# TensorE's order of z, w1/w2 products and folds, and an opening that waits for less, in a Mamba block with a ternary FFN

### What is the reference?

```python
x = _layernorm(x + _L0_attn_ref(x, ...), axis=-1)   # a Mamba block
x = _layernorm(x + _L0_ffn_ref(x, ...), axis=-1)    # a gated FFN with ternary weights
...
xz = jnp.einsum('bld,ed->ble', hidden_states, in_proj_w)
x, z = (xz[..., :d_inner], xz[..., d_inner:])        # d_inner = 512
xc = conv(x, 4 taps) + conv_b;  u = xc * jax.nn.sigmoid(xc)
x_dbl = jnp.einsum('bld,ed->ble', u, x_proj_w)       # 64 + 16 + 16 columns: dt, B, C
delta = jax.nn.softplus(jnp.einsum('blr,dr->bld', dt_lo, dt_proj_w) + dt_proj_b)
def step(h, inp):                                    # 2048 steps, n = 16 states
    d_t, u_t, b_t, c_t = inp
    dA = jnp.exp(d_t[..., None] * A)
    h = dA * h + (d_t * u_t)[..., None] * b_t[:, None, :]
    y_t = jnp.einsum('bdn,bn->bd', h, c_t)
    return (h, y_t)
y = (ys + u * D_param) * (z * jax.nn.sigmoid(z));  out = einsum(y, out_proj_w)
...
h = silu(x @ w1.T * s1) * (x @ w2.T * s2)            # 256 -> 1024
h = gelu(h @ h1.T * sh1);  h = gelu(h @ h2.T * sh2);  out = h @ w3.T * s3
```

### What was edited?

In TensorE's program the fold of a step stands one slot earlier (FOLD_AFTER 9 in place of 10), in the same slot as a spread of B and ahead of it; VectorE's gate keeps its slot. The z products are pulled apart (slots 24 to 37 in place of 26 to 33) and one w1/w2 product moves from slot 38 to 26. In the opening, `w_in` and `xT` are loaded first, `w_in` has a semaphore of its own, TensorE's and ScalarE's first x products no longer wait for the other weights and the constants (they wait for those behind the x products), and ScalarE takes the exponential of `a_neg` after them. The first four w1/w2 blocks are loaded in slot 62 in place of slot 40 of the pass that comes before the first tile; its scans start in slot 44.

```diff
-Z_SLOTS = range(26, 26 + KI * KM)
+Z_SLOTS = (24, 25, 27, 29, 31, 33, 35, 37)
...
-FOLD_AFTER = 10
-GATE_AFTER = GC - JC + FOLD_AFTER + 1
+FOLD_AFTER = 9
+GATE_AFTER = GC - JC + FOLD_AFTER + 2
...
-AB_PLACES = ((23, 0), (25, 0), (28, 2), (30, 2), (32, 2), (34, 2), (36, 2), (38, 1), (40, 1), (41, 0), (44, 2), (46, 2),
+AB_PLACES = ((23, 0), (25, 0), (26, 2), (28, 2), (30, 2), (32, 2), (34, 2), (36, 2), (40, 1), (41, 0), (44, 2), (46, 2),
              (48, 2), (50, 2), (52, 2), (60, 2))
...
-W12_FIRST = 40
+W12_FIRST = 62
...
-        WEIGHTS = 12
+        WEIGHTS = 11
...
+            sp.dma_start(w_in[:], in_wT.rearrange("(k p) e -> p k e", p=P)).then_inc(w_in_in, 16)
+            load_xT(OPENING)
             for dst, src in (
-                (w_in[:], in_wT.rearrange("(k p) e -> p k e", p=P)),
...
-            load_xT(OPENING)
...
         def _(pe):
-            pe.wait_ge(weights_in, 16 * WEIGHTS)
-            pe.wait_ge(consts, 2)
+            pe.wait_ge(w_in_in, 16)
...
-                    pe.wait_ge(ab_sb, ab_done(tile_before(t), (7, 15, 16)[c - 1]))
+                    pe.wait_ge(ab_sb, ab_done(tile_before(t), (8, 15, 16)[c - 1]))
...
-                    elif e in (7, 9):
-                        pe.wait_ge(z_sb, nxt.count(KI, 3 if e == 7 else 4))
+                    elif e in (8, 9):
+                        pe.wait_ge(z_sb, nxt.count(KI, e - 5))
...
             for i in range(X_SLOTS[0], X_SLOTS[-1] + 1):
                 early(OPENING, i)
+            pe.wait_ge(weights_in, 16 * WEIGHTS)
+            pe.wait_ge(consts, 1)
...
         def _(act):
-            act.wait_ge(weights_in, 16 * WEIGHTS)
             act.preload_act_table_set(EXP_LN)
-            act.activation(a_neg[:], a_neg[:], ACT.Exp).then_inc(a_exp, 1)
-            act.wait_ge(consts, 2)
...
             for i in range(X_SLOTS[0], X_SLOTS[-1] + 2):
                 early(OPENING, i)
+            act.wait_ge(weights_in, 16 * WEIGHTS)
+            act.activation(a_neg[:], a_neg[:], ACT.Exp).then_inc(a_exp, 1)
+            act.wait_ge(consts, 2)
```

More of the change, by code:

```diff
@@ L293, in mamba_stage @@
         p_mm, p_dt, p_b, p_y, decays = bank[0:2], bank[2], bank[3], bank[4], bank[5:8]
-        weights_in = sem("weights_in")
+        w_in_in, weights_in = sem("w_in_in"), sem("weights_in")
         zeroed = sem("zeroed")
@@ L401, in _, with load_xT @@
         def _(sp):
+            def load_xT(t):
+                sp.dma_start(xT_sb[:], xT[t.b, :, t.tt * NT:(t.tt + 1) * NT]
+                             .rearrange("(k p) t -> p k t", p=P)).then_inc(xT_in, 16)
+            sp.dma_start(w_in[:], in_wT.rearrange("(k p) e -> p k e", p=P)).then_inc(w_in_in, 16)
+            load_xT(OPENING)
             for dst, src in (
-                (w_in[:], in_wT.rearrange("(k p) e -> p k e", p=P)),
                 (w_xp[:], xp_wT.rearrange("(k p) e -> p k e", p=P)),
@@ L416, in _ @@
                 sp.dma_start(dst, src).then_inc(weights_in, 16)
-            def load_xT(t):
-                sp.dma_start(xT_sb[:], xT[t.b, :, t.tt * NT:(t.tt + 1) * NT]
-                             .rearrange("(k p) t -> p k t", p=P)).then_inc(xT_in, 16)
             def copies(t, c):
```

### Where does the old version spend its time?

One profiled execution on the slowest core, in us unless ns is written; L12 is line 12 of the kernel. 1 busy time (PEld: TensorE's weight loads), 2 busy tenths in 40 slices (PEclk: granted clock), 3 DMA queues, 4 the chain that ended last, 5 costly groups with the idle time before them and its releaser, 6 DMA issues. The chain is left out here.

```text
span 3077.0 us, 40971 instructions
## 1 busy us (share of the span) xinstructions
PE 2754.1 (90%) x11540; PEld 1625.5 (53%) x11540; DVE 2304.9 (75%) x2650; ACT 2038.6 (66%) x3600; POOL 1703.3 (55%) x839
## 2 busy tenths in 40 slices
PE   5788988998898898888898886889999999999997
PEld 1243343343343343343343332678888888888886
DVE  5999999999999999999999999344444444444442
ACT  3778878777877877877877877555555455555442
POOL 3799898898988888988988988300000000000000
PEclk8799999899999999989989987999999999999999
DMA  7466566466476465475475466543222222222210
GB/s 256 105 178 168 135 175 170 122 188 164 124 192 157 129 195 149 135 195 143 139 198 140 141 189 195 198 147 95 69 75 89 68 82 84 80 68 89 75 42 15
DMA packets 239645, 412.04 MB, mean 134 GB/s; under 512 B 23264, under 2 KB 63456, under 8 KB 239456
## 3 DMA queue, kind: packets, MB, share of 16 engines
q1 hardware_dynamic: 175680, 297.67, 35.5%
q10 hardware_dynamic: 63776, 112.22, 11.2%
HBM read 285.55 MB, written 124.26 MB: 133 GB/s over the span
## 5 line engine op out<-in xcount | busy, mean ns | idle before, releaser
L1283 DVE TENSOR_TENSOR_SCAN h<-bank,state,db 128x512 f32<-128x512 f32 x1024 | 1246.0, 1263 | 69.9 <-POOL db L1154 48.7
L1143 POOL TENSOR_TENSOR hc<-h,c_rows 128x1024 f32<-128x1024 f32 x512 | 1200.8, 2374 | 170.7 <-PE bank L660 134.5
L918 ACT ACTIVATE bank<-d_bc,a_neg 128x512 f32<-128x512 f32 x1024 | 693.6, 685 | 204.0 <-DVE h L1283 173.7
L1624 ACT ACTIVATE hring<-s_bank,sc 128x512 f32<-128x512 f32 x248 | 170.4, 687 | 488.6 <-PE s_bank L1557 488.2
L1557 PE MATMUL s_bank<-mid,h_r 128*128 128x512 f32 x2048 | 468.7, 390 | 4.6 <-DVEq L1651 4.6
L1267 DVE TENSOR_TENSOR db<-bank,du_bc 128x2048 f32<-128x2048 f32 x192 | 434.4, 2262 | 6.7 <-issue 6.7
L1557 PEld LDWEIGHTS s_bank<-mid,h_r 128*128 128x128 f32 x2048 | 385.5, 188 | 85.5 <-ACTq L1595 5.0
L732 PE MATMUL bank<-x_t,w 128*128 128x512 f32 x1088 | 372.3, 469 | 39.2 <-ACT ab L995 39.1
L633 PE MATMUL bank<-bc,w_spread 64*128 64x512 f32 x272 | 145.7, 547 | 201.6 <-DVE db L1267 199.9
L660 PE MATMUL bank<-hc,fold_w 128*32 128x512 f32 x2048 | 308.4, 678 | 5.5 <-DVE uz L1307 5.3
L732 PEld LDWEIGHTS bank<-x_t,w 128*128 128x128 f32 x1088 | 207.8, 204 | 190.9 <-issue 101.7
(11 more groups left out here) (147 smaller groups left out, 3740.5 us busy)
## 6 DMA issues: line engine op xcount, KB each, us to landing
ab<-ab ACTq DMA_DIRECT2D x272, 256.0 KB, 3.5
du_bc<-du_rows SPq DMA_DIRECT2D x256, 256.0 KB, 4.8
d_bc<-d_rows SPq DMA_DIRECT2D x256, 256.0 KB, 7.9
s_abr<-ab SPq DMA_DIRECT2D x120, 512.0 KB, 3.9
w<-w ACTq DMA_DIRECT2D x136, 256.0 KB, 3.1
d_rows<-sp_r SPq DMA_DIRECT2D x64, 256.0 KB, 2.6
du_rows<-sp_w SPq DMA_DIRECT2D x64, 256.0 KB, 2.2
x<-res SPq DMA_DIRECT2D x17, 512.0 KB, 8.8
```

The lines of the kernel that those rows point to most:

```text
L918: act.activation(decays[DECAY_BANK[g]][:], d_bc[c % 2][:, j, :], ACT.Exp, scale=a_neg[:, g:g + 1]).then_inc(decay, 1)
L1143: pool.tensor_tensor(hc[:, k % HCSTEPS, at:at + HG], h[:, H_SLOT[k], at:at + HG], c_rows[:, q, :].unsqueeze(1).broadcast_to([P, HG, NT]), ...
L1283: dve.tensor_tensor_scan(h[:, H_SLOT[k], j, :], decays[DECAY_BANK[g]][:], db[:, k % DBSTEPS, j, :], state[:, g:g + 1], ALU.mult, ALU.add). ...
L1624: act.activation(hring[c % RING][:], p_h[m % HBANKS][:], ACT.Gelu, scale=sc[:, 2 + layer, m:m + 1]).then_inc(gelu, 1)
```

### What were the times without the change?

| | |
|---|---|
| median of 3 runs | 3078.45 us |
| the profiled execution's own time | 3078.75 us, span 3077.0 us |
| TensorE busy, mean granted clock | 2754.1 us (90%), 0.931 |
| VectorE / ScalarE / GpSimd busy | 2304.9 / 2038.6 / 1703.3 us |
| first scan starts, last scan starts | 81.4, 1930.8 us |
| from 82 to 1950 us: busy TensorE / VectorE / ScalarE / GpSimd | 1620.7 / 1773.2 / 1440.7 / 1659.2 us |

### What was predicted before the run?

The prediction took VectorE to bound the first stage, with at most 95 us of idle time to gain. From 3078.5 us it took 26 for the loop and 9 for the opening: 3043.5, say 3044 us, range 3020 to 3068.

### What happened to the run time?

New time over old: 0.9782, so faster.

The changed kernel takes 3012.0 us (median of 4 runs, 3011.42 to 3013.43) beside 3079.65 us for the one before on the same chip: ratio 0.9782, 95% interval 0.9765 to 0.9799, or 67.7 us faster. The forecast was 3044 us with a range of 3020 to 3068.

A forecast was written before the change was run, and what follows sets the result against it.

The forecast's parts named there:

- What bounds the loop: First stage, 82 to 1950 us: VectorE busy 1773 of 1868 us, so at most its 95 us of idle time can be gained.
- The loop's term: First stage: fold earlier and ahead of the spread removes over half of VectorE's 48.7 us waiting for `db`; 26 us gained.
- The spread z and w1/w2 products: TensorE's slots in the first stage: moving these products takes work off no bound; given nothing.
- The opening: Before the first scan: 4.3 us from earlier x products, 5 us from the first decays' shorter wait for `d_bc`; 9 us taken.
- The way to the other side: TensorE delivers rows of B and later folds late; VectorE waits 3 us more in each of 16 tiles: 3092 us; slower 0.07.

### Why was the prediction wrong in size and right in its main mechanism?

The direction and the cause were right, the size was half: 35 us were forecast, 67.7 us measured (3012.0 us, below the range).

**The main cause.** VectorE bounds the first stage. It waited 48.7 us for a product of GpSimd, and GpSimd was late as its buffer was freed by folds of TensorE that stood one slot late and behind a spread that waits for VectorE. Moving the folds one slot forward and ahead of the spread, and nothing else, brought the kernel from 3079.8 to 3020.9 us, 58.9 us; VectorE's wait for GpSimd fell to 1.7 us. The spread's wait is only one way in which a fold came late. The fold for which GpSimd waited 0.81 us, until 1083.31 us, in the kernel before stood behind other work: TensorE was busy 8.88 of the 9.00 us from the end of a spread's wait, part of them on its lower clock (last row under the clock below).

**What bounds the loop: right.** The forecast named VectorE's idle time as all that could be had, 95 us, and GpSimd's late `db` as its largest part. Of the 91.8 us of idle time from first to last scan 37.0 us are left after the change.

**The loop's term: mis-sized, 26 us for 60.3.** This is the step that failed. The forecast kept almost half of the 48.7 us, since TensorE was 87% busy and "its other work still delays some folds". The trace after the change has none of the 48.7 us. A busy share says nothing of slack: `db` took 4.55 us of GpSimd, in a window of four back-to-back scans of 4.80 us, so GpSimd had to be only slightly earlier, by the 0.2 to 1.8 us that the waits lasted, for each of them to vanish whole. One slot was enough for that: with the folds one slot earlier but still behind the spread the waits were down to 0.7 us, although GpSimd still waited 91.1 us for folds; VectorE's longer waits for ScalarE in that kernel also gave GpSimd time, and no run parts the two. The other 11.6 us were not in the sum at all: waits of VectorE for the rows of B and C, for the gate's folds and without a releaser that the profile shows, which fell by 13.2 us (12.0 to 7.9, 1.8 to 0.2, 7.7 to 0.2), against 8.4 us more of waits for ScalarE's decays and logarithms (13.3 to 18.5, 8.2 to 11.4), then 1.3 us of small gaps, and 5.5 us of VectorE's busy time. Some of the last is that operations which follow one another without a gap overlap: four scans in a row are 4.80 us, a lone one 1.25 to 1.28.

**Two ways in which the fold was helped: both count.** With the fold one slot earlier but still behind the spread, the kernel took 3053.2 us, 26.6 us faster than before; ahead of the spread it took 3020.9 us. So by the medians the slot is worth about 27 us (20 to 33) and the order within the slot another 32 us, of which the two traced executions show 23. The forecast put both into one number. The second part does not come through GpSimd: behind the spread VectorE waited only 0.7 us for GpSimd, but 57.3 us for ScalarE in place of 36.6 us, and ScalarE waited 119.2 us for TensorE's w1/w2 products, and 52.2 us with the fold ahead. The Trainium skill, page "TensorE: Matmul & The Clock Gate", section "Architectural detail: the array is 16× 32×32, not 1× 128×128", says that ScalarE and VectorE take their instructions strictly in order; by that rule a late product holds up every decay behind it in ScalarE's program. These sums agree with it, but no run here isolated that step, and with only the skip products moved ahead of the spread ScalarE waited as long for those products, 118.0 us, while VectorE waited only 26.1 us for ScalarE. Why the order within the slot is worth so much stays open.

**The spread z and w1/w2 products: nothing, as forecast, but not for the reason given.** The changed kernel with the old slots took 3012.96 us beside 3012.0. The forecast said that they move work off no bound. Put alone into the kernel before they gave 34 us (3045.4 us; 18 to 45 by the interval): VectorE's wait for GpSimd fell to 17.4 us. Other work of TensorE ahead of the folds did delay GpSimd. They and the fold cure the same wait, and the fold cures nearly all of it. The gains of 59, 34 and 13 us of the three parts alone add up to 106 us where the whole is 67.7.

**The opening: right, 9 us forecast, 7.95 us in the trace.** The x products started 8.7 us earlier (7.58 us), and VectorE's tests of the weights, which end at 52.2 us, swallowed all but 3.6 us of it, with 4.3 forecast; the first decays' wait for their rows, 13.30 us before and 7.26 after, gave the rest, 4.3 us, with 5 forecast. The forecast had these rows' transfers share the queues with the first four w1/w2 blocks. By the bytes they do not share one: queue q10 moved 2.10 MB from 55 to 90 us before and 1.05 MB from 50 to 90 us after, less by the four blocks of 256 KB, and the rows are in what q1 moved. The rows took a median of 9.4 us from issue to landing before and 7.6 us after; no run moved the blocks alone, so their share of the 4.3 us is not shown. The new opening put alone into the kernel before took 3067.0 us, 12.8 us faster by medians, ratio 0.9931 to 0.9969; its traced execution, the slowest of four, gained 5.8 us of span, and the part of the median above 8 us is not explained.

**The way to the other side: it did not come.** The feared late rows of B would show as VectorE waiting for the spread before its own `db`, and no such wait is in the trace. TensorE's w1/w2 products wait 2.6 us in 9 waits for softplus, and 2.6 us also with these products in their old slots, so the one in slot 26 adds nothing to it.

**A rival on the clock: it does not carry the main cause, and is open for the rest.** In the kernel before, skip products and the fold behind a wait of 4.48 us ran in a stretch with a granted clock of 0.52, the lower level of 1.2 GHz; the stretch behind it was at 1.00, 2.4 GHz. TensorE's rows of these stretches, and of the 9 us ahead of the fold named above (length, busy, granted clock):

```profile
1073.10:1077.80 4.70, 4.68 (x18) 0.52 0.30 112
1078.00:1090.00 12.00, 12.00 (x65) 1.00 0.95 207
...
1073.00:1082.00 9.00, 8.88 (x33) 0.75 0.47 133
```

The change lifted the mean clock of the scan stretch from 0.90 to 0.94, and skip products went from 1038 to 609 ns. It is tempting to call that the gain. With only the skip products put ahead of the spread they ran at 619 ns, and the kernel took 3074.8 us, 3.4 us less. That run is a weak test: TensorE as a whole was only 14.1 us less busy, as folds (693 ns) and products with `w_xp` now ran slow. The run with the folds one slot earlier but behind the spread is the stronger one: skip products still took 954 ns and folds 692, and VectorE's wait for GpSimd fell from 48.7 to 0.7 us all the same. Nor does TensorE's busy time set the kernel's: the changed kernel took 3012.0 us with 1570.0 us of it from first to last scan, and with the z and w1/w2 products in their old slots 3013.0 us with 1553.5. The Trainium skill, page "TensorE: Matmul & The Clock Gate", section "HAM oscillation — how this bites in real kernels", tells of bursts that each start on the slow clock behind a wait. The trace agrees with the slow stretch behind the wait. What the slow clock of the folds themselves costs is priced by no run: eight of them took 1.94 us behind the 4.48 us wait and 1.06 us elsewhere, and it may be part of what the order within the slot is worth.

### What carries over to other kernels?

Where an instruction that frees a buffer for a second engine stands behind one that waits for the bounding engine, put it ahead: look at who is released by each instruction behind a long wait, not at the wait. A short, repeated wait on the bound (here 39 times, 1.8 us at most) vanishes whole once its producer is earlier by the length of the wait, so price it by the margin gained per occurrence, and not by a share for the busy engine in between. The kernel need not gain as much: with this wait down to 0.7 us the folds behind the spread gave 26.6 us, as VectorE's waits for ScalarE rose from 33.5 to 57.3 us. Parts of a change that cure the same wait do not add: of two that gave 59 and 34 us alone, the second gave nothing on top that the runs resolve (1 us).

### What did the runs show of the hardware that was not expected?

VectorE's timeline in the kernel before (start, duration; x4 are four scans without a gap):

```profile
1084.96 4.80 DVE L1283 TENSOR_TENSOR_SCAN h<-bank,state,db 128x512 f32<-128x512 f32 x4
...
1094.38 1.27 DVE L1283 TENSOR_TENSOR_SCAN h<-bank,state,db 128x512 f32<-128x512 f32 x1
```

An operation of VectorE costs less in a row than alone: four scans took 4.80 us, 1.20 us each, where a lone one took 1.25 to 1.28 us. In the changed kernel VectorE was busy 5.5 us less with the same 1417 instructions and 54.8 us less idle time. This overlap may not be all of it: with the fold moved alone the idle time was as small (37.6 us), and the busy time about 4 us less. And a wait of TensorE of 4.48 us was followed by 4.70 us at a granted clock of 0.52, in which eight skip products took 1.93 us; in the changed kernel, where no long wait stands ahead of them, eight took 1.06 us.
